# The order of transposes and attends within a slot of a fused one-layer language-model kernel

**Trace summary.** How to read it: one execution, slowest core, us unless ns; L and a number is a source line. 1 busy time by engine, 2 the same in 40 slices (tenths; PEclk the granted TensorE clock), 3 DMA queues, 4 the chain that set the end, 5 groups by cost and what they waited for, 6 DMA issues and landing times.

```text
span 544.2 us, 10068 instructions
## 1 busy us (share of the span) xinstructions
PE 461.9 (85%) x3223; PEld 360.6 (66%) x3223; DVE 370.9 (68%) x1525; ACT 321.5 (59%) x820; POOL 133.8 (25%) x157
## 2 busy tenths in 40 slices
PE   3965988988888888888898888888888888888885
PEld 2845877767666666666676676667666667666652
DVE  5543656777777777878777777777777777777653
ACT  5462365566666666666666666666666666666620
POOL 2131100322222222222222222222222222222211
PEclk9995556799999999999999999999999999999998
DMA  8694222233334444443334443333334444441001
GB/s 293 227 306 178 64 101 103 73 114 128 133 136 141 142 141 140 141 142 123 134 127 141 141 139 127 120 119 122 126 131 142 142 140 141 142 141 40 25 34 39
DMA packets 16285, 71.28 MB, mean 131 GB/s; under 512 B 1842, under 2 KB 1874, under 8 KB 12226
## 3 DMA queue, kind: packets, MB, share of 16 engines
q0 software_dynamic: 7520, 52.43, 28.7%
q1 hardware_dynamic: 8714, 18.21, 9.9%
HBM read 58.29 MB, written 12.35 MB: 130 GB/s over the span
## 4 chain that ended last, share of the span: by engine, by line
issue 61%; POOL 21%; PE 13%; DVE 3%; ACT 1%; DMA 1%; POOLq 0%; SPq 0%; DVEq 0%
POOL wq L321 8%; POOL wq L286 5%; POOL rows L281 5%; PE av L791 3%; POOL rstd L325 3%; PE av L694 3%; PE ring L768 2%; PE av L750 2%; PE tl L816 1%; ACT WT L387 1%; DMA tbl<-table 1%; DVE rows L577 1%; PE tl L670 0%; PE ring L718 0%; PE tl L750 0%
## 5 line engine op out<-in xcount | busy, mean ns | idle before, releaser
L791 PEld LDWEIGHTS av<-v_blk,WT 128*128 128x128 f32 x1408 | 230.5, 204 | 122.7 <-ACT WT L387 106.0
L791 PE MATMUL av<-v_blk,WT 128*128 128x66 f32 (+1 forms) x1408 | 241.0, 267 | 54.5 <-ACT WT L387 52.4
L387 ACT COPY WT<-ring 128x512 f32<-128x512 f32 x192 | 102.3, 533 | 176.7 <-PE ring L768 175.3
L768 PE MATMUL ring<-ident,rows 128*128 128x128 f32 x672 | 197.9, 297 | 0.0
L816 PE MATMUL tl<-packed,parts 128*128 128x512 f16 x640 | 195.2, 384 | 2.3 <-DVE parts L646 1.4
L394 ACT ACTIVATE rows<-rows,nb 128x168 f32<-128x168 f32 x512 | 188.0, 430 | 11.3 <-DVE nb L577 11.3
L577 DVE CUSTOM_DVE_ANT_0 rows<-rows,lcount,neg_one 128x168 f32<-128x168 f32 x512 | 174.2, 387 | 10.7 <-DMA rows<-quad_rows,ids_col 10.7
L768 PEld LDWEIGHTS ring<-ident,rows 128*128 128x128 f32 x672 | 138.2, 206 | 10.9 <-ACT rows L394 0.3
L612 DVE TENSOR_TENSOR parts<-tl,parts 128x512 f16<-128x512 f32 x32 | 22.1, 691 | 91.3 <-ACT parts L409 91.3
L816 PEld LDWEIGHTS tl<-packed,parts 128*128 128x128 f16 x640 | 71.9, 113 | 17.6 <-issue 1.6
L321 POOL TENSOR_TENSOR wq<-wv,bias_b 128x512 f32<-128x512 f32 x32 | 42.7, 1333 | 164.5 <-DVE wv L622 154.4
(11 more groups left out here) (109 smaller groups left out, 236.2 us busy)
## 6 DMA issues: line engine op xcount, KB each, us to landing
out<-wv SPq DMA_DIRECT2D x32, 256.0 KB, 2.2
quad_rows<-by_id SPq DMA_DIRECT2D x4, 441.0 KB
score_rows<-by_id SPq DMA_DIRECT2D x1, 1764.0 KB
wk<-wk_t SPq DMA_DIRECT2D x1, 1024.0 KB, 6.3
wq<-wq_t SPq DMA_DIRECT2D x1, 1024.0 KB, 8.5
wv<-wv_t SPq DMA_DIRECT2D x1, 1024.0 KB, 10.7
wp<-wp_t SPq DMA_DIRECT2D x1, 1024.0 KB, 12.9
wf<-wf_t SPq DMA_DIRECT2D x1, 1024.0 KB, 14.5
```

The costliest lines, as they stand in the source:

```text
L387: nc.scalar.copy(WT[:, m % NWT, 0:nblk, :], ring[m % NRING][:, 0:nblk * P].rearrange("p (a i) -> p a i", i=P)).then_inc(s_ring_out, 1)
L768: mm = nc.tensor.transpose(ring[m % NRING][:, step * P:step * P + P], rows[:, t % NROW, k * P:k * P + P], ident[:])
L791: mm = nc.tensor.matmul(av[b][:, at:at + V1 * (1 + two)], WT[:, m % NWT, step, :], v_blk[:, k // UB, k % UB, :, :].rearrange("p s d -> p ( ...
```

**Starting point.**

- time, median of 3: 546.2 us (545.18 to 546.28)
- time of the profiled execution: 546.02 us
- its span in the profile: 544.2 us
- mean granted TensorE clock, share of full: 0.944
- PE busy: 461.9 us (85%)
- PE weight loads busy: 360.6 us (66%)
- DVE busy: 370.9 us (68%)
- ACT busy: 321.5 us (59%)
- attend matmuls (L791): idle before, by the copy of WT: 52.4 us
- attend weight loads (L791): idle before, by the copy of WT: 106.0 us

**Computes.**

```python
h = softmax(table, axis=1)[ids]                       # 4 x 1024 x 512
x = layernorm(h)
q, k, v = (x @ Wq.T), (x @ Wk.T), (x @ Wv.T)          # 16 heads of 32
scores = q @ k.T / sqrt(32); causal mask; attn = softmax(scores)
h = h + (attn @ v) @ Wp.T
w_t = clip(round(weight / mean(abs(weight))), -1, 1)
h = h + layernorm(h) @ (w_t * scale).T + bias
```

**Change tried.** The four transposes of a slot are issued together, ahead of its attends and passes, where before each step of a slot held one attend and then one transpose. Attends still work on the unit one behind.

```diff
                     place_values()
                     for step in range(STEPS):
                         transpose(0, 1, step)
+                if (u := unit_at(n, LT)) is not None and n != LA:
+                    for step in range(STEPS):
+                        transpose(*u, step)
                 for step in range(STEPS):
                     if (u := unit_at(n, LA)) is not None:
                         attend(*u, step)
-                    if (u := unit_at(n, LT)) is not None and n != LA:
-                        transpose(*u, step)
                     for at, which in H_AT.items():
                         if (t := tile_at(n, at)) is not None:
                             project(t, wp_passes, which, step, s_olo, s_h, s_wplo)
```

**Effect.** The kernel now needs 15.4% less time.

| | before | after |
|---|---|---|
| time, median | 546.2 us | 462.3 us (459.18 to 464.79, 4 runs) |
| ratio of the times | | 0.846, 95% interval 0.841 to 0.852 |
| time of the profiled execution | 546.02 us | 459.18 us |
| its span | 544.2 us | 457.4 us |
| PE busy | 461.9 us (85%) | 425.7 us (93%) |

A forecast was written before the change was run, and what follows sets the result against it. The kernel was taken as bound by a TensorE-ScalarE round trip, 3.3 us of a 14.3 us tile. With 2.6 us of waiting gone and some friction, a tile takes 12.0 us; 2.3 us x 31 tiles = 71 us, so 475 us, range 458 to 498.

The forecast's parts named there:

- The forecast of 475 us: Whole kernel: 2.3 us saved in each of 31 steady tiles, 71 us, giving 475 us; faster by over 0.2% at 0.95.
- The step that a tile would lose 2.6 us of waiting: TensorE's wait for ScalarE's copy out of PSUM: nearly all goes, counted as 2.6 us of time per tile.
- The copy starts later than was supposed: ScalarE's copy (0.58 us) was to start about 0.5 us into the slot, covered by attends and passes of 1 to 2 us.
- the 12.0 us per tile: Steady tile after the change: TensorE needs about 11.7 us, VectorE about 11.4; two engines this near cost a little, so 12.0.
- VectorE as the next bound, at 11.4 us per tile: VectorE's own work and other waits, without its 2.9 us wait per tile for the cast of o: about 11.4 us.
- The 2.6 us as a sum of gaps: Gaps on TensorE's weight loads per tile: 0.87 + 2 x 0.48 + 2 x 0.39 = 2.6 us.
- The way to the slower side: Exponentials too late for the slot's head: 0.1 us more per slot over 192 slots, about 565 us; slower at 0.03.
- the estimated slack of over 1 us: Transposes at the slot's head need exponentials of the slot two before, 1.09 us behind a copy, leaving over 1 us.

**Why the prediction was right, and where its sum was off.**

**The main cause.** TensorE no longer waits for ScalarE's copy of a unit out of PSUM. Before, the last transpose of a slot, the copy and the next slot's first attend followed one another with little beside the copy (nothing, a turn, or two passes), and the attends' weight loads stood idle 106.0 us for it; after, 1.3 us. A tile of six slots went from 14.36 to 11.70 us. Between the same two fetches of score rows, 25 tiles apart, that is 359.4 against 292.8 us, a gain of 66.6 us; the tiles ahead of that stretch and behind it gain the other 20 us of the span. A kernel that keeps the old order, but attends one slot later, loses the same wait and takes 486.0 us against 546.2; a kernel that keeps the row but puts it at the end of the slot is slower than before, at 698.8 us in its one execution, and at 16.15 us for a tile that ran at the full clock throughout. So it is the distance between the transposes and the attends that need them, and not the grouping, that pays.

**The forecast of 475 us, in a range of 458 to 498.** The time lies in the range, 12.7 us below the forecast. The step that a tile would lose 2.6 us of waiting was right: 2.66 us went. The copy starts later than was supposed, 0.85 us into the slot and not 0.5, but the next slot's own row of transposes also stands ahead of the attends, and in the shortest slot the copy is done 0.4 us before them. The mis-sized term is the 12.0 us per tile, which was 11.7 us of TensorE's own work plus 0.3 us for friction between two engines at nearly the same load. The measured tile takes 11.70 us, with TensorE busy in 170.0 of 170 us; 0.3 us over 31 tiles are 9 of the 12.7 us. Another 2 us are the tile before, taken as 14.3 us and measured as 14.37; the last 1 us was not traced.

**VectorE as the next bound, at 11.4 us per tile.** Too high. That figure, VectorE's work and other waits, took out only one of its waits, the one for ScalarE's cast of o, the attention's output, to f16. In the tiles after, VectorE still waits 10.2 + 4.4 + 2.2 us in 170 us (14.5 tiles), 1.2 us per tile, and is busy for 151.0 us, 10.4 us per tile. So its own need is about 10.5 us, and in this kernel it was never that close to TensorE.

**The 2.6 us as a sum of gaps.** Right in sum, not in its parts. The sum was 0.87 us for the slot without other work, twice 0.48 us where a turn follows, and twice 0.39 us for the gaps of 0.74 us, in which 0.35 us of passes were taken as still running. The last two slots gained 0.55 and 0.58 us, and the slot with a single transpose, left out of the sum, gained 0.10 us. Against that stands a price that was not in the sum: in a slot without passes the row of transposes and then the attends are slower than the mixed pairs, 1.28 us against 1.13, and the other three slots gained 0.71 and twice 0.36 us. That the errors offset each other is luck.

**The way to the slower side.** It supposed that the row would stand at the slot's head behind late exponentials, 0.1 us more per slot than now. TensorE's transposes waited 1.0 us for them in the whole kernel; the estimated slack of over 1 us was enough.

**What the row's place gives beyond the wait.** With attends two slots behind in both, the row ahead takes 467.8 us and the mixed order 486.0. In the mixed order ScalarE's copy comes only after a slot's last transpose, and the exponentials and the cast of o behind it are late too: the first f16 pass waits for VectorE's low part of o, 1.06 us in the tile read. With the row ahead and the same lag that wait is 1.1 us in 170 us. In the mixed order it comes to 28.6 us on the weight loads of 25 tiles; without it a tile there would take 11.5 to 11.7 us, an estimate from these figures, so the distance alone would then give about what the change gives, if no other wait took its place. The mixed order without this wait was not tried.

**What to carry to other kernels.**

Where one engine fills a buffer, a second empties it and the first uses the result, look at what stands between the last fill and the first use: put the fills at the head of the stage and all independent work behind them, and the round trip is covered without a longer pipeline or another buffer. Read the gaps on the weight loads as well as on the matmuls, whose modelled ends hide about half of them, since the gain lay between the two here: the wait was 106.0 us on the loads and 52.4 us on the matmuls, and the change gained 83.9 us. Lengthening the lag instead also moves every later stage, and may bring a new wait between two of them.

**What the runs showed of the hardware that was not expected.**

- Gaps can come with a lower clock. With the row at the end of the slot TensorE stood still, in a tile at the full clock, for 0.91 us in three slots and for 0.47 to 0.70 us in the others. Its granted clock went back and forth between the level of 2.4 GHz (1.00) and that of 1.2 GHz (0.50), 0.79 in the mean from 100 to 650 us: it was 1.00 from 291.53 to 300.70 us, where gaps of 0.91 us ended at 294.79 and 298.55 us and a third at 300.77 us, and 0.57 from 300.77 to 308.40 us, where the two gaps were 0.22 us. Four loads of a turn took 0.47 us at the one level and 0.87 us at the other. The kernel before, with one gap of 0.87 us in a tile and the others from 0.48 to 0.74, kept 1.00 from 100 to 525 us. That the gaps lower the clock is read from these two kernels, one of them run once; no run separates it. The Trainium skill (TensorE: Matmul & The Clock Gate, section "HAM oscillation — how this bites in real kernels") tells of waits inside a loop, there longer ones for DMA, that send the engine back to its cold clock again and again; this trace agrees on the back and forth, with waits of under 1 us.
- Vector work beside GpSimd: an add and row minimum that takes 0.39 us took 1.39 us where it started 0.14 us after GpSimd's add of the bias (254.81 and 254.67 us, the kernel with mixed order and the longer lag), and it ended 0.2 us after that add. Both kernels with the longer lag show it about once per tile: 201.7 and 202.2 us of these operations, against 174.2 us in the kernels before and after, where other vector work fell beside the add: a batch-norm operation with one input, which took 0.69 us beside it and 0.68 us away from it. By the Trainium skill (SBUF — State Buffer, section "SBUF: two separate sides") a vector operation with two SBUF inputs and a GpSimd operation that reads SBUF lock the same pair of ports for a whole instruction; the trace agrees, with 1.39 us for the operation with two inputs.
- Order and pace at the full clock: an attend whose neighbours are attends takes 0.21 us, and a pair of an attend and a transpose 0.28 us, less than the 0.32 us of the two in rows of their own kind.
- The four executions after spread by 1.2%, and the time goes with the mean granted clock: 459.18, 461.20, 463.42 and 464.79 us at 0.951, 0.944, 0.941 and 0.935. In the profiled one the clock is 1.00 in the steady stretch; it is low in the opening stretch, 0.78 from 0 to 84 us.
